# Neighbouring tokens and slots on one partition, later fills, and one engine for the remainders

### Which function is being tuned?

```python
x = x + tanh(g_xattn[0]) * attention(ctx, layernorm(x), mask, ...)    # 32 x 64 tokens of 128, 16 heads of 64
x = x + tanh(g_ffn[0]) * moe(layernorm(x), gate_w, wi_gate, wi_up, wo)

def moe(x, gate_w, wi_gate, wi_up, wo):        # N = 2048 tokens, E = 8 experts, F = 512, capacity 320
    probs = softmax(x_flat @ gate_w.T); w, idx = top_k(probs, 2); w = w / sum(w)
    for k in range(2):
        onehot = idx[:, k, None] == arange(E)
        pos = (cumsum(onehot, axis=0) - 1)[token, idx[:, k]]       # place in the expert, in token order
        valid = pos < capacity
        disp[idx[:, k], pos] = x_flat                               # where valid
        y = (silu(disp @ wi_gate.T) * (disp @ wi_up.T)) @ wo.T
        out += where(valid, w[:, k] * y[idx[:, k], pos], 0)
```

### Which lines change?

Tokens: within a group (and within 512 rows of the final stage) a partition holds two neighbouring tokens instead of token p of each block of 128; the slots of an expert lie five neighbours to a partition. Numbers of tokens, positions and row offsets follow. The fill of `x_slots` is issued behind the third group's load, and the fill of `y_tokens` is split in two that are issued with later groups. GpSimd's share of the hidden layer's remainders goes to VectorE.

```diff
+        def pairs(ap):
+            return ap.rearrange("p (n c) d -> p n (c d)", c=TC)
+        def pairs_of_rows(rows):
+            return rows.rearrange("(n p c) d -> p n (c d)", p=P, c=TC)
         def pick(eng, k):
...
-                eng.dma_start(y_pick[:, k, 4 * r:4 * r + 4], y_tokens[row:row + 512, :].rearrange(
-                    "(c p) d -> p c d", p=P)).then_inc(picked[k][r], 16)
+                eng.dma_start(pairs(y_pick[:, k, 4 * r:4 * r + 4]), pairs_of_rows(y_tokens[row:row + 512, :])
+                              ).then_inc(picked[k][r], 16)
...
-            sp.wait_ge(empty_ready, 2)
-            sp.dma_start(x_slots.rearrange("(c p) d -> p c d", p=P),
-                         empty[:].unsqueeze(1).broadcast_to((P, SLOTS // P, ROW))).then_inc(slots_empty, 16)
-            sp.dma_start(y_tokens.rearrange("(c p) d -> p c d", p=P),
-                         empty[:, 0:D].unsqueeze(1).broadcast_to((P, TOP_K * NT, D))).then_inc(slots_empty, 16)
             for n in range(2, 5):
...
                 load_tok(n, n % 2)
+                if n == 2:
+                    sp.wait_ge(empty_ready, 2)
+                    sp.dma_start(x_slots.rearrange("(c p) d -> p c d", p=P),
+                                 empty[:].unsqueeze(1).broadcast_to((P, SLOTS // P, ROW))).then_inc(slots_empty, 16)
...
+                if n in (3, 4):
+                    k = n - 3
+                    sp.dma_start(y_tokens[k * N:(k + 1) * N].rearrange("(c p) d -> p c d", p=P),
+                                 empty[:, 0:D].unsqueeze(1).broadcast_to((P, NT, D))).then_inc(rows_empty, 16)
...
-                sp.dma_start(xe[:, p], x_slots[bass.ds(e * ROWS, ROWS), :].rearrange("(c p) d -> p c d", p=P)
+                sp.dma_start(xe[:, p], x_slots[bass.ds(e * ROWS, ROWS), :].rearrange("(p c) d -> p c d", p=P)
...
-            sp.dma_start(x1_all[:], x1_tokens.rearrange("(c p) d -> p c d", p=P)).then_inc(in_x1, 16)
+            sp.dma_start(pairs(x1_all[:]), pairs_of_rows(x1_tokens)).then_inc(in_x1, 16)
...
-            def hidden_rest(e, f):                                   # GpSimd
-                pool.wait_ge(hid_hi, e * UNITS + f + 1)
-                pool.tensor_tensor(hid[:, 0, 1, f], hid_full[:, f], hid[:, 0, 0, f].bitcast(F32),
-                                   ALU.subtract).then_inc(hid_lo[0], 1)
...
-                for f in range(FC):
-                    hidden_rest(e, f)
...
+            pool.wait_ge(rows_empty, 16 * TOP_K)
             experts(expert)
...
-                act.copy(flat(yt[:]), y_bank[:, 0:GT]).then_inc(y_copied, 1)
+                act.copy(yt[:], y_bank[:, 0:GT].rearrange("p (t c) -> p c t", c=TC)).then_inc(y_copied, 1)
...
-                    hot = [flat(onehot[:, TOP_K * a:TOP_K * (a + 1)]) for a in range(c + 1)]
-                    pe.matmul(o, before[:], hot[c], start=True, stop=False)
-                    for a in range(c):
-                        pe.matmul(o, ones[:], hot[a], start=False, stop=False)
+                    hot = [flat(onehot[:, TOP_K * a:TOP_K * (a + 1)]) for a in range(TC)]
+                    for a in range(TC):
+                        pe.matmul(o, (upto if a < c else before)[:], hot[a], start=a == 0, stop=False)
...
-                    if ln and i == 1:                                # VectorE
+                    if ln and i == (2 if start else 1):
                         ln_stats_of(g + 2, p, h + 2, range(GB // 2))
...
-            def hidden_rest(e, f):                                   # VectorE
-                rest(hid[:, 1, 1, f], hid_full[:, f], hid[:, 1, 0, f], hid_hi, e * UNITS + FC + f + 1, hid_lo[1])
+            def hidden_rest(e, u):
+                k, f = divmod(u, FC)
+                rest(hid[:, k, 1, f], hid_full[:, u % 4], hid[:, k, 0, f], hid_hi, e * UNITS + u + 1, hid_lo[k])
...
-                    if u >= FC:
-                        dve.wait_ge(hid_lo[0], e * FC + u - FC + 1)
                     dve.tensor_tensor(hid_full[:, u % 4], silu[:, u % 2], q_bank[u % 2][:, 0:CAP], ALU.mult
                                       ).then_inc(hid_done, 1)
...
-                    if u > FC:
-                        hidden_rest(e, u - FC - 1)
+                    if u > 0:
+                        hidden_rest(e, u - 1)
```

More of the change, by code:

```diff
@@ L83, in flamingo_block @@
         before = sb("before", [P, P], BF16)
+        upto = sb("upto", [P, P], BF16)
         ones = sb("ones", [P, P], BF16)
@@ L211, in flamingo_block @@
         empty_ready, slots_empty = sem("empty_ready"), sem("slots_empty")
+        rows_empty = sem("rows_empty")
         const_step, consts = sem("const_step"), sem("consts")
@@ L316, in pick @@
                 row = k * N + r * 512
-                eng.dma_start(y_pick[:, k, 4 * r:4 * r + 4], y_tokens[row:row + 512, :].rearrange(
-                    "(c p) d -> p c d", p=P)).then_inc(picked[k][r], 16)
+                eng.dma_start(pairs(y_pick[:, k, 4 * r:4 * r + 4]), pairs_of_rows(y_tokens[row:row + 512, :])
+                              ).then_inc(picked[k][r], 16)
         def load_late(eng, r):
-            eng.dma_start(late[:, 4 * r:4 * r + 4], y_late[r * 512:(r + 1) * 512, :].rearrange(
-                "(c p) d -> p c d", p=P)).then_inc(late_in[r], 16)
+            eng.dma_start(pairs(late[:, 4 * r:4 * r + 4]), pairs_of_rows(y_late[r * 512:(r + 1) * 512, :])
+                          ).then_inc(late_in[r], 16)
         @block.sync
@@ L335, in load_resid @@
             def load_resid(n, p):
-                sp.dma_start(x1[:, p], x_flat[n * GT:(n + 1) * GT, :].rearrange("(c p) d -> p c d", p=P)
+                sp.dma_start(x1[:, p], x_flat[n * GT:(n + 1) * GT, :].rearrange("(p c) d -> p c d", p=P)
                              ).then_inc(in_resid[p], 16)
@@ L363, in _ @@
                 load_tok(n, n % 2)
+                if n == 2:
+                    sp.wait_ge(empty_ready, 2)
+                    sp.dma_start(x_slots.rearrange("(c p) d -> p c d", p=P),
+                                 empty[:].unsqueeze(1).broadcast_to((P, SLOTS // P, ROW))).then_inc(slots_empty, 16)
             def store_x1(n, p):
                 sp.wait_ge(x1_done, n + 1)
-                sp.dma_start(x1_tokens[n * GT:(n + 1) * GT, :].rearrange("(c p) d -> p c d", p=P), x1[:, p]
+                sp.dma_start(x1_tokens[n * GT:(n + 1) * GT, :].rearrange("(p c) d -> p c d", p=P), x1[:, p]
                              ).then_inc(x1_stored[p], 16)
@@ L428, in _ @@
                 sp.wait_ge(final_done, 4 * r + 4)
-                sp.dma_start(out_flat[r * 512:(r + 1) * 512, :].rearrange("(c p) d -> p c d", p=P),
-                             part[:, 4 * r:4 * r + 4]).then_inc(stored, 16)
+                sp.dma_start(pairs_of_rows(out_flat[r * 512:(r + 1) * 512, :]), pairs(part[:, 4 * r:4 * r + 4])
+                             ).then_inc(stored, 16)
             sp.wait_ge(stored, 64)
@@ L461, in _ @@
             pool.wait_ge(const_step, count[0])
+            const(pool.memset(upto[:], 0.0))
             const(pool.memset(ones[:], 1.0))
@@ L465, in _ @@
             pool.wait_ge(const_step, count[0])
+            const(pool.affine_select(out=upto[:], in_=upto[:], compare_op=ALU.is_gt, fill=1.0, base=0,
+                                     pattern=[[-1, P]], channel_multiplier=1))
             const(pool.memset(first_row[0:1], 1.0))
@@ L472, in _ @@
             const(pool.iota(iota_i[:], [[1, E]], base=0, channel_multiplier=0))
-            const(pool.iota(token_i[:], [[P, NT]], base=0, channel_multiplier=1))
+            const(pool.iota(token_i[:], [[GT, NG], [1, TC]], base=0, channel_multiplier=TC))
             for k in range(TC * TOP_K):
@@ L479, in _ @@
             const(pool.affine_select(out=row_offset[:], in_=row_offset[:], compare_op=ALU.is_gt, fill=float(N),
-                                     base=CAP, pattern=[[-P, SC]], channel_multiplier=-1))
+                                     base=CAP, pattern=[[-1, SC]], channel_multiplier=-SC))
             pool.wait_ge(const_step, count[0])
@@ L584, in group @@
                 if y and not tail:
-                    pool.wait_ge(slots_empty, 32)
+                    pool.wait_ge(slots_empty, 16)
             schedule(pool, group)
@@ L1405, in expert @@
                     if u == 0 and not first:
-                        hidden_rest(e - 1, FC - 1)
-                    if u > FC:
-                        hidden_rest(e, u - FC - 1)
+                        hidden_rest(e - 1, UNITS - 1)
+                    if u > 0:
+                        hidden_rest(e, u - 1)
                     if u == 0 and not first and not (isinstance(e, int) and e == 1):
@@ L1422, in _ @@
             experts(expert)
-            hidden_rest(E - 1, FC - 1)
+            hidden_rest(E - 1, UNITS - 1)
             dve.wait_ge(ye_free, E - 1)
```

### Where does the old version spend its time?

The page is one execution under the profiler, slowest core; times in us unless marked ns, Lnnn a source line. Parts: engine busy times, 40 slices in busy tenths (PEclk is TensorE's granted clock), DMA queues, the critical chain, the costliest instruction groups (busy, mean ns, idle before and its releaser), DMA issues.

```text
span 420.7 us, 8904 instructions
## 1 busy us (share of the span) xinstructions
PE 377.4 (90%) x2822; PEld 347.5 (83%) x2822; DVE 291.3 (69%) x795; ACT 296.2 (70%) x962; POOL 229.2 (54%) x297
## 2 busy tenths in 40 slices
PE   7988799999999999999999999877799999999700
PEld 7977689999899889889889887766699999999600
DVE  2536767778978978888876677868556665666565
ACT  3677888888788888888888867536566666666440
POOL 5433625535675674764872643735035777777760
PEclk9999999999999999999999999996899999999965
DMA  6993000012130130130030030063601112220087
GB/s 188 236 232 110 28 0 2 25 52 64 40 107 8 44 106 0 44 106 12 14 101 14 22 107 2 20 182 119 170 0 45 51 47 60 60 63 27 24 221 200
DMA packets 48293, 31.06 MB, mean 74 GB/s; under 512 B 3037, under 2 KB 45291, under 8 KB 48256
## 3 DMA queue, kind: packets, MB, share of 16 engines
q1 hardware_dynamic: 42480, 24.82, 22.6%
q0 software_dynamic: 2304, 4.20, 3.1%
q10 hardware_dynamic: 3472, 1.58, 1.4%
HBM read 18.51 MB, written 12.62 MB: 74 GB/s over the span
## 4 chain that ended last, share of the span: by engine, by line
PE 69%; DVE 9%; POOL 5%; issue 5%; DMA 4%; ACT 3%; SPq 2%; ACTq 0%; POOLq 0%; DVEq 0%
PE q L830 13%; PE pxb L830 12%; PE yb L830 11%; PE sc L921 10%; PE sc L830 7%; PE tr L930 6%; DVE px L1176 2%; POOL probs L520 2%; SPq L327 2%; PE sc L917 1%; DMA y_late<-ye,row_i 1%; PE rb L1122 1%; DMA xe<-x_slots 1%; PE tr L1058 1%; PE q L873 1%
## 5 line engine op out<-in xcount | busy, mean ns | idle before, releaser
L699 ACT ACTIVATE probs<-sc,neg_max 128x128 f32<-128x128 f32 x256 | 90.8, 367 | 35.6 <-DVE neg_max L1220 34.1
L520 POOL TENSOR_TENSOR probs<-probs,rsums 128x512 f32<-128x512 f32 x64 | 66.8, 1045 | 53.7 <-DVE rsums L1225 53.5
L921 PE MATMUL sc<-XT,q 128*128 128x128 f32 x512 | 67.6, 275 | 0.0
L921 PEld LDWEIGHTS sc<-XT,q 128*128 128x128 f32 x512 | 62.7, 193 | 0.1
L830 PE MATMUL pxb<-probs_t,X 128*128 128x512 f32 x192 | 60.2, 422 | 2.1 <-DVE px L1176 1.9
L1220 DVE TENSOR_REDUCE neg_max<-sc 128x4 f32<-128x512 f32 x64 | 44.2, 690 | 20.5 <-PE sc L921 15.0
L830 PE MATMUL q<-lat_t,A 128*128 128x256 f32 x360 | 57.0, 295 | 1.2 <-DVE lat_t L1176 1.2
L830 PE MATMUL yb<-px,Bw 128*128 128x256 f32 x384 | 56.7, 286 | 0.7 <-ACT yt L716 0.6
L1403 DVE TENSOR_TENSOR hid_full<-silu,q 128x320 f32<-128x320 f32 x64 | 31.1, 486 | 32.9 <-ACT silu L795 32.8
L1176 DVE TENSOR_TENSOR probs_t<-tr,probs_t 128x512 fp32r<-128x512 f32 x64 | 43.9, 687 | 13.0 <-ACT probs_t L707 11.6
L699 ACT ACTIVATION_READ_ACCUMULATOR probs<-sc,neg_max 128x1 f32 x256 | 52.1, 204 | 0.0
(11 more groups left out here) (190 smaller groups left out, 749.3 us busy)
## 6 DMA issues: line engine op xcount, KB each, us to landing
x_slots<-empty SPq DMA_DIRECT2D x1, 2580.0 KB, 20.2
xe<-x_slots SPq DMA_DIRECT2D x8, 322.5 KB, 3.2
y_tokens<-empty SPq DMA_DIRECT2D x1, 2048.0 KB, 25.1
ew_early<-in_L_ffn_wi_gate_dram SPq DMA_DIRECT2D x5, 256.0 KB, 2.9
ew_early<-in_L_ffn_wi_up_dram SPq DMA_DIRECT2D x5, 256.0 KB, 3.5
ew_early<-in_L_ffn_wo_dram SPq DMA_DIRECT2D x5, 256.0 KB, 4.0
tok<-in_ctx_dram SPq DMA_DIRECT2D x8, 128.0 KB
tok<-in_x_dram SPq DMA_DIRECT2D x8, 128.0 KB
```

Of the source, the lines that this page charges most:

```text
L520: pool.tensor_tensor(probs[:, i % 2], probs[:, i % 2], rsums[:, i % 2].unsqueeze(2).broadcast_to((P, PAIRS, P)), ALU.mult).then_inc(norm_d ...
L699: act.activation(probs[:, r, j], sc_bank[r][:, j * P:(j + 1) * P], ACT.Exp, bias=neg_max[:, r, j:j + 1], accum_out=sums[:, r, j:j + 1]).th ...
L921: mm = pe.matmul(s[:, j], flat(q[:, p, b, h:h + 2]), XT[:, p, b], start=False, stop=j == PAIRS - 1, skip_group_check=True)
```

### How fast was the old version?

| | before |
|---|---|
| time, median of 3 | 422.53 us |
| the profiled execution: time / span | 422.56 / 420.7 us |
| TensorE busy | 377.4 us (90%) |
| VectorE / ScalarE / GpSimd busy | 291.3 / 296.2 / 229.2 us |
| fill of `x_slots`, 2580 KB, issue to landing | 20.2 us |
| fill of `y_tokens`, 2048 KB, issue to landing | 25.1 us |
| load of an expert's slots, 322.5 KB, median | 3.2 us |
| a pick, 256 KB, median (sync / scalar queue) | 5.8 / 6.5 us |
| DMA packets | 48293, 45291 of them under 2 KB |

### Did it help?

The edit saved 1.1% of the run time.

The changed kernel takes 417.42 us (median of 4 runs, 416.07 to 419.66), the kernel before beside it 422.68 us (421.95 to 423.41): ratio 0.9888, 95% interval 0.985 to 0.9927, so 1.1% faster. The profiled execution took 417.49 us, its span is 415.7 us.

A forecast was written before the change was run, and what follows sets the result against it. TensorE was taken to bound the attention groups and the experts, with the change acting elsewhere. Sum: 422.5 - 2.5 - 1 - 3.5 = 415.5 us, 8 times in 10 between 412 and 419 us.

The forecast's parts named there:

- Start: Load of the third group's tokens, queued behind two fills: of VectorE's 4.02 us wait about 2.5 reach TensorE, -2.5 us.
- Experts: First half's remainders move from GpSimd to VectorE, which rises from 47.09 to some 60.5 us; TensorE still bounds, 0 us.
- Hand-over: First load of gathered rows, 4.46 us on the chain: five neighbouring slots in one piece take off an estimated 1 us.
- Tail: After the experts: sends freed of GpSimd's remainders, picks some 2 us earlier, landings and loads somewhat shorter; together -3.5 us.
- The other side: Experts: VectorE, near 80% busy, delays 64 gate products by 0.15 us each, +9.6 us, ending about 425 us; slower 0.04.

### Why the prediction came out as it did

The forecast was 415.5 us, faster, as the sum of 2.5 us at the start, 1 us at the hand-over to the experts, nothing in the experts and 3.5 us in the tail. Measured were 417.42 us, 1.1% less than before. The kernel is faster for two reasons. The third group's load no longer queues behind the fills: with that part alone the scores behind it began 1.92 us earlier, at a time ratio of 0.9963. And the final loads move 1 KB instead of 512 B at a time: with the new order of tokens and slots alone, a pick (a load of the experts' rows for 512 tokens) landed in 5.2 and 5.9 us instead of 5.8 and 6.5, the late rows of the last expert came in 1.2 us sooner behind their send, the stretch from the experts' last products to the end fell from 24.77 to 22.65 us, and the ratio was 0.9968. These two together, without the moved remainders, gave 0.9891; the whole change gave 0.9888.

- **Start.** Forecast: of VectorE's 4.02 us of waiting, 2.5 reach TensorE. The mechanism was right and the size too large: 1.79 us. TensorE's two pauses in that stretch, 1.40 and 1.32 us, became one of 1.03 us, since the statistics of the new load still put two operations of GpSimd (39.35 to 40.80 us) ahead of the normalisation that TensorE waits for. The other profiles with the fills ahead of the load start these scores at 44.63 and 45.11 us, the others with the fills behind it and the granted clock at 1.00 at 43.05 and 43.30 us; so the gain is 1.3 to 2.1 us.
- **Experts.** Forecast: VectorE has room for all remainders, so nothing changes. For the remainders this held: moved alone they left TensorE busy 77.00 of 77.00 us and the experts at 92.42 us (92.43 before). What the forecast left out are the loads inside the experts: in the whole change one landed only after 5.22 us, TensorE waited 0.97 us for it, and the experts took 93.64 us. All loads inside the experts landed in 3.1 to 3.3 us before. Why some are slower now is open; the slots' order is not the whole reason, as with the old order put back two of them still took 4.0 and 4.2 us.
- **Hand-over.** Forecast: 1 us from the longer pieces of the gathered rows. The load itself went from 4.46 to 4.06 us, and over four profiles of each order from about 4.3 to 3.6; the stretch fell by 1.44 us. About 1 us of that lies behind the load and is not to be put down to it: in the kernel before, the first transposes took up to 448 ns instead of 270 ns at a lower granted clock (0.74 between 286 and 306 us, 0.89 after). That the stretch gained more than the forecast is luck: the load itself gave 0.4 to 0.7 us. With the slots' old order put back the time ratio was 0.9892: what five slots to a partition gain here they give back inside the experts.
- **Tail.** Forecast: 3.5 us, first from GpSimd's sends, freed of the remainders, and only "somewhat" from longer pieces. Measured: 2.78 us. This step failed in its attribution. With the remainders alone moved, the picks were issued 1.5 us earlier relative to the last products, but the last send of the late rows only 0.7 us (7.03 us behind the products' start instead of 7.77), as GpSimd then waited 1.07 us for the last expert's rows. The stretch was 1.67 us shorter, and the timed ratio was 0.9991 (0.9971 to 1.0012). With the new order alone the stretch was 2.12 us shorter and the ratio 0.9968 (0.9941 to 0.9996). The traces do not rank the two, as two kernels with the same end differ there by 0.4 to 0.5 us (24.77 and 24.29 us; 22.65 and 23.05 us). That the moved remainders add little is shown by the whole change without them, at 0.9891. Beside the new order they are worth 0.7 to 1.1 us in the traces, so the two overlap.
- **What the new order shortens.** Before, VectorE had finished with the picked rows and then stood for 1.50 us until the late rows came. With the new order alone this wait is gone, and VectorE is done with the picked rows only 0.5 us sooner; so most of the 2.12 us is the late rows. Their last send went out at the same distance, 7.77 us behind the last products, and the loads that need its rows were issued 4.69 us later instead of 5.85; with the new order it is 3.97 to 4.82 us in five profiles, without it 5.25 to 6.05 us in three. That the shorter picks make room for these rows is argued and was not tested by itself.
- **What caps the tail.** In the changed kernel the chain runs through VectorE's weighing of the first choice: its twelve last operations took 7.04 us. Three of the sixteen are slow, 1.34 to 2.13 us, each beside one of GpSimd's three sums and done about 0.15 us behind that sum; the others take 0.33 to 0.35 us. (The slowest began 0.7 us ahead of its sum, beside a send; why it did not end before the sum is open.) The collision is not new: in the kernel before the twelve took 6.44 us, single ones up to 1.42 us, and the wait for the late rows hid it. With GpSimd's sums moved to VectorE all sixteen took 347 ns in the mean instead of 579. The GPSIMD Engine Reference of the Trainium skill (Specifications) lists the SBUF interfaces as shared with VectorE, with contention for VectorE instructions that have two SBUF inputs; these operations have two, and the trace agrees: 579 ns beside the sums, 347 ns without them.
- **The other side.** The strongest way to a slower kernel was that VectorE delays each of 64 gate products by 0.15 us. No such delay is in any trace: between 306 and 392 us TensorE's only wait in the changed kernel is the 0.97 us for a load.

The timed runs do not add up finely: the three parts alone sum to 0.78%, the whole is 1.12%, and the intervals are 0.2 to 0.4% wide on either side. How much the remainders alone are worth in time is open between nothing and 0.3%.

### What carries over to other kernels?

Put bulk fills behind the small load that an engine will wait for, and read the size of the gain from the pauses of the engine that bounds the stage, not from the wait of the engine in front of it. Two ways to bring the same data earlier do not add up; ask which wait comes next once it is there. A place for work on VectorE or GpSimd is costed with what the other of the two does at that moment, since a 0.35 us operation of VectorE took 1.3 to 2.1 us beside a sum of GpSimd. Such a cost can hide behind a wait and come to light once the wait is gone.

### What did the runs show of the hardware?

- Rows of 1 KB landed faster than rows of 512 B: picks of 256 KB went from 5.8 to 5.2 us with the new order alone, issued at the same distance from the last products. Over all profiles a pick took 5.1 to 5.6 us on the sync queue and 5.6 to 6.1 on the scalar queue in five kernels with 1 KB rows, 5.8 to 6.2 and 6.5 to 6.6 in three with 512 B. The page "DMA: Bandwidth & Descriptors" of the Trainium skill (Specifications) gives 512 B as the smallest transfer for line rate; by that the longer pieces would have brought nothing, and the measurement decides.
- A send of an expert's rows by GpSimd took at most 1.02 us in the four kernels in which GpSimd computes half of the remainders, and up to 1.23 to 1.29 us in the four in which VectorE computes all of them.
- The same pause of 0.92 us on TensorE near 26 us left the granted clock over the next 5 us at 1.00 in six of eight profiles and at 0.67 in two. In those two the scores near 43 us began about 1.6 us later than in the profiles with the same early load and the clock at 1.00. Single executions that differ by 2 us say nothing about a part worth 1 us.
